# Prefix key stage with squares summed on TensorE, gates two units behind, casts held back; scan products grouped by kind

### What does this kernel compute?

```python
xn = rmsnorm(x, ln1_w)                      # x * rsqrt(mean(x*x) + eps) * w
k = xn @ Wk * scaling
gk = log_sigmoid(xn @ Wkg1 @ Wkg2 + bkg2) / 16
...
def step(S, inp):                           # 16 heads, key 64, value 128
    qt, kt, vt, gt = inp
    S = S * exp(gt)[..., None] + kt[..., None] * vt[..., None, :]
    return S, einsum('bhk,bhkd->bhd', qt, S)
...
x = x + (silu(g) * norm(o)) @ Wo            # then the SwiGLU MLP, the norm, the FFN, the norm
```

### Which lines change?

The squares of the prefix pieces no longer go through VectorE's accumulator: TensorE multiplies each bf16 square by a bf16 matrix of 1/2048 and sums over a group in bank 7, and the 16 columns of the gate's first product are summed in bank 4 piece by piece too (pre_stat). These four matmuls per piece are issued six units ahead. The first group's units 0 to 3 do their key products piece by piece. The gate product of unit n is issued behind the key product of unit n+2 and the transposition of unit n behind that of n+5; ScalarE and VectorE handle pieces ten units ahead of the scan, where it was eight. Four buffers hold squares, where it was two. Four of the casts of Wk wait for piece 4, those of xtm for pieces 12 and 18, and the others for piece 25. In the scan, the four products with VV come first and then the four with the state, where they alternated.

```diff
@@ -456,9 +458,14 @@
                     in_=Wkg1.ap().rearrange("(dk p) n -> p dk n", p=128)).then_inc(*S.dma("cgp"))
         e.dma_start(out=wkg2[:, :], in_=wkg2_d[:, :]).then_inc(*S.dma("cgp"))
         for i in range(8):
+            if i == 4:
+                e.wait_ge(*S.at("xs", ("p", 4)))
             e.dma_start(out=XX[1][:, i * 2048:(i + 1) * 2048], in_=Wk[i, :, :]).then_inc(*S.dma(f"wk{i}"))
+        e.wait_ge(*S.at("xs", ("p", 12)))
         xtm_load(0)
+        e.wait_ge(*S.at("xs", ("p", 18)))
         xtm_load(1)
+        e.wait_ge(*S.at("xs", ("p", 25)))
         for i in range(6):
             ring_load(("q", 0, i))
         wv_load(0, 0)
...
@@ -530,7 +537,7 @@
         e.wait_ge(*S.all("of"))
 
     def sync_program(e):
-        for dst, src in ((onesf, onesfc), (actc, actcc), (ln1, ln1_d), (ident, identc), (mask, maskc),
+        for dst, src in ((onesb, onesbc), (actc, actcc), (ln1, ln1_d), (ident, identc), (onesf, onesfc), (mask, maskc),
                          (ones128, ones128c), (ln2, ln2_d), (bg, bgc_d)):
             e.dma_start(out=dst[:, :], in_=src[:, :]).then_inc(*S.dma("csp"))
         for n in range(32):
...
@@ -723,30 +730,67 @@
 
         e.wait_ge(*S.all("csp"))
         e.wait_ge(*S.all("cgp"))
-        for g in range(4):
-            e.wait_ge(*S.at("acc", ("p", 8 * g + 7)))
-            stat(7, ("pms", g), [accp[:, 0:512], accp[:, 512:1024]])
-            e.wait_ge(*S.at("xs", ("p", 8 * g + 7)))
-            p = bank(4, ("pz1", g))
-            for dk in range(PC):
-                k = e.matmul(p[0:16, 0:512], wkg1[:, dk * 16:(dk + 1) * 16], xs(g, dk), start=dk == 0, stop=dk == PC - 1)
-            k.then_inc(*S.up("mm", ("pz1", g)))
-            for p8 in range(8):
+        def pre_stat(n):
+            g, j = divmod(n, 8)
+            if j == 0:
+                bank(7, ("pms", g))
+                bank(4, ("pz1", g))
+            e.wait_ge(*S.at("sqx", ("p", n)))
+            for i in range(2):
+                k = e.matmul(pb[7][:, 0:512], onesb[:, :], sqp(n % 4)[:, i * 512:(i + 1) * 512],
+                             start=n % 8 + i == 0, stop=j == 7 and i == 1)
+            k.then_inc(*S.up("mm", ("pms", g) if j == 7 else ("pst", n)))
+            e.wait_ge(*S.at("xs", ("p", n)))
+            for i in range(2):
+                dk = 2 * j + i
+                k = e.matmul(pb[4][0:16, 0:512], wkg1[:, dk * 16:(dk + 1) * 16], xs(g, dk), start=dk == 0, stop=dk == PC - 1)
+            if j == 7:
+                k.then_inc(*S.up("mm", ("pz1", g)))
+
+        def pre_key_part(g, p8, dk):
+            o = p8 * 2048 + dk * 128
+            return e.matmul(pb[p8 % 4][:, 0:512], XX[1][:, o:o + 128], xs(g, dk), start=dk == 0, stop=dk == PC - 1)
+
+        for j in range(8):
+            pre_stat(j)
+            for p8 in range(4):
+                if j == 0:
+                    e.wait_ge(*S.at(f"wk{p8}"))
+                    bank(p8, ("pk", 0, p8))
+                pre_key_part(0, p8, 2 * j)
+                k = pre_key_part(0, p8, 2 * j + 1)
+                if j == 7:
+                    k.then_inc(*S.up("mm", ("pk", 0, p8)))
+        def pre_gate(n):
+            g, p8 = divmod(n, 8)
+            if p8 == 0:
+                e.wait_ge(*S.at("pb4", ("pz1", g)))
+            p = bank(5, ("pz", g, p8))
+            e.matmul(p[:, 0:512], wkg2[0:32, p8 * 128:(p8 + 1) * 128],
+                     zr[0:32, (g % 2) * 512:(g % 2 + 1) * 512], start=True,
+                     stop=True).then_inc(*S.up("mm", ("pz", g, p8)))
+
+        for n in range(32):
+            g, p8 = divmod(n, 8)
+            if n >= 4:
                 if g == 0:
                     e.wait_ge(*S.at(f"wk{p8}"))
-                p = bank(p8 % 4, ("pk", g, p8))
+                elif p8 == 0:
+                    e.wait_ge(*S.at("xs", ("p", 8 * g + 7)))
+                bank(p8 % 4, ("pk", g, p8))
                 for dk in range(PC):
-                    o = p8 * 2048 + dk * 128
-                    k = e.matmul(p[:, 0:512], XX[1][:, o:o + 128], xs(g, dk), start=dk == 0, stop=dk == PC - 1)
+                    k = pre_key_part(g, p8, dk)
                 k.then_inc(*S.up("mm", ("pk", g, p8)))
-                if p8 == 0:
-                    e.wait_ge(*S.at("pb4", ("pz1", g)))
-                p = bank(5, ("pz", g, p8))
-                e.matmul(p[:, 0:512], wkg2[0:32, p8 * 128:(p8 + 1) * 128],
-                         zr[0:32, (g % 2) * 512:(g % 2 + 1) * 512], start=True,
-                         stop=True).then_inc(*S.up("mm", ("pz", g, p8)))
-                if 8 * g + p8 >= 3:
-                    pre_transpose(*divmod(8 * g + p8 - 3, 8))
+            if 8 <= n + 6 < 32:
+                pre_stat(n + 6)
+            if n >= 2:
+                pre_gate(n - 2)
+            if n >= 5:
+                pre_transpose(*divmod(n - 5, 8))
+        pre_gate(30)
+        pre_gate(31)
+        pre_transpose(3, 3)
+        pre_transpose(3, 4)
         for p8 in range(5, 8):
             pre_transpose(3, p8)
         for u in range(32):
...
@@ -793,10 +837,11 @@
             p = bank(4 + g4 % 2, ("oo", h, c, g4))
             for q, hd in enumerate(four(g4)):
                 e.matmul(p[:, q * 128:(q + 1) * 128], VV[:, c * 2048 + hd * 128:c * 2048 + (hd + 1) * 128],
-                         pm(g4 % 2)[:, q * 128:(q + 1) * 128], start=True, stop=False)
+                         pm(g4 % 2)[:, q * 128:(q + 1) * 128], start=q == 0, stop=False)
+            for q, hd in enumerate(four(g4)):
                 p8, ps = hd // 2, (hd % 2) * 64
                 k = e.matmul(p[:, q * 128:(q + 1) * 128], S_bf[ps:ps + 64, p8 * 128:(p8 + 1) * 128],
-                             dd(c, DG)[ps:ps + 64, p8 * 128:(p8 + 1) * 128], start=False, stop=True)
+                             dd(c, DG)[ps:ps + 64, p8 * 128:(p8 + 1) * 128], start=False, stop=q == 3)
             k.then_inc(*S.up("mm", ("oo", h, c, g4)))
 
         def turn(h, c):
...
@@ -1014,7 +1059,7 @@
         def square_piece(key, src, dst, landed, prev):
             e.wait_ge(*landed)
             if prev is not None:
-                e.wait_ge(*S.at("acc", prev))
+                e.wait_ge(*prev)
             e.activation(dst, src, AF.Square).then_inc(*S.up("sqx", key))
 
         def softplus(key, dst):
...
@@ -1029,8 +1074,13 @@
             e.wait_ge(*S.at(f"pb{i}", key))
             e.activation(dst, dst, AF.Exp, scale=-0.5).then_inc(*S.up("root", key))
 
+        def pre_freed(n):
+            if n < 0:
+                return None
+            return S.at("mm", ("pms", n // 8) if n % 8 == 7 else ("pst", n))
+
         def pre_square(n):
-            square_piece(("p", n), xst(n % 4), sqp(n % 2), S.at(f"xp{n % 4}", ("p", n)), ("p", n - 2) if n >= 2 else None)
+            square_piece(("p", n), xst(n % 4), sqp(n % 4), S.at(f"xp{n % 4}", ("p", n)), pre_freed(n - 4))
 
         def pre_decay(g, p8):
             r = rb(p8 % 2, 0, 512)
...
@@ -1043,7 +1093,7 @@
                    pb[6].bitcast(BF16)[:, 0:512].rearrange("p (a b) -> p a b", a=4)).then_inc(*S.evac(6))
 
         e.wait_ge(*S.all("csp"))
-        for j in range(8):
+        for j in range(10):
             pre_square(j)
         for g in range(4):
             e.wait_ge(*S.at("mm", ("pms", g)))
...
@@ -1057,6 +1107,8 @@
             for p8 in range(8):
                 n = 8 * g + p8
                 key = ("p", g, p8)
+                if n + 10 < 32:
+                    pre_square(n + 10)
                 e.wait_ge(*S.at("mm", ("pz", g, p8)))
                 if n >= 2:
                     e.wait_ge(*S.at("scan", ("p", *divmod(n - 2, 8))))
...
@@ -1066,15 +1118,13 @@
                     pre_decay(*divmod(n - 1, 8))
                 if n >= 3:
                     pre_turned(*divmod(n - 3, 8))
-                if g < 3:
-                    pre_square(n + 8)
         pre_decay(3, 7)
         for p8 in range(5, 8):
             pre_turned(3, p8)
         for u in range(32):
             if 1 <= u < 17:
                 n = u - 1
-                prev = (0, n - 2) if n >= 2 else ("p", 30 + n)
+                prev = S.at("acc", (0, n - 2)) if n >= 2 else pre_freed(31)
                 square_piece((0, n), xst(n % 2), sqp(n % 2), S.at(f"xp{n % 2}", (0, n)), prev)
             if u in (13, 23):
                 g = 0 if u == 13 else 1
...
@@ -1262,6 +1313,8 @@
                 k = e.tensor_scalar(dst(2 * j + i), src[:, i * 512:(i + 1) * 512], ln1[:, 2 * j + i:2 * j + i + 1], None,
                                     ALU.mult)
             k.then_inc(*S.up("xs", key))
+            if acc is None:
+                return
             e.wait_ge(*S.at("sqx", key))
             if j == 0:
                 e.tensor_copy(acc, sq).then_inc(*S.up("acc", key))
...
@@ -1271,11 +1324,9 @@
 
         def pre_piece(n):
             g, j = divmod(n, 8)
-            if j == 0 and g >= 1:
-                e.wait_ge(*S.at("mm", ("pms", g - 1)))
-                if g >= 2:
```

(14 more changed lines are left out.)

### Where does the old version spend its time?

How to read it: one execution, slowest core, us unless ns; L and a number is a source line. 1 busy time by engine, 2 the same in 40 slices (tenths; PEclk the granted TensorE clock), 3 DMA queues, 4 the chain that set the end, 5 groups by cost and what they waited for, 6 DMA issues and landing times.

```text
span 5420.3 us, 64804 instructions; the slowest of 8 cores (5402.8 to 5420.3 us)
## 1 busy us (share of the span) xinstructions
PE 5046.7 (93%) x23356; PEld 2295.7 (42%) x23826; DVE 2400.3 (44%) x3267; ACT 883.2 (16%) x1323; POOL 284.5 (5%) x526
## 2 busy tenths in 40 slices
PE   3799988699889999999999999989999999999997
PEld 1344443244434444444444444434444444444443
DVE  4764475535744332222343222378766772211124
ACT  3520165202631000000100000010000001000000
POOL 1000000000000000000000000000000000000000
PEclk9899988899889999999999999999999999999998
DMA  8152834837259977677787667678776774422354
GB/s 165 55 117 35 173 81 90 210 66 170 60 134 218 193 169 156 152 171 159 164 194 165 157 146 160 152 229 266 242 226 215 252 244 141 137 78 78 112 158 150
DMA packets 270457, 845.57 MB, mean 156 GB/s; under 512 B 32416, under 2 KB 32544, under 8 KB 270144
## 3 DMA queue, kind: packets, MB, share of 16 engines
q1 hardware_dynamic: 196224, 585.38, 34.1%
q0 software_dynamic: 73920, 256.02, 27.4%
HBM read 931.59 MB, written 127.93 MB: 195 GB/s over the span
## 4 chain that ended last, share of the span: by engine, by line
PE 85%; DVE 5%; DMA 5%; ACT 3%; issue 2%; SPq 0%; DVEq 0%; ACTq 0%
PE pb L714 53%; PE pb L964 11%; PE pb L985 6%; PE pb L1002 6%; PE pb L856 4%; DMA TMP<-xm 2%; DMA TMP<-x1d 1%; PE pb L761 1%; DMA TMP<-xp 1%; PE pb L699 1%; PE pb L740 1%; DVE TMP L1415 1%; DVE TMP L1270 1%; DVE TMP L1304 1%; PE pb L798 0%
## 5 line engine op out<-in xcount | busy, mean ns | idle before, releaser
L714 PE MATMUL pb<-XA,ring 128*128 128x512 bf16 x6511 | 1453.7, 383 | 30.6 <-DVE TMP L1609 13.7
L714 PE MATMUL pb<-XB,ring 128*128 128x512 bf16 x6513 | 1452.0, 382 | 10.1 <-issue 3.3
L714 PEld LDWEIGHTS pb<-XA,ring 128*128 128x128 bf16 x6656 | 654.2, 99 | 819.1 <-issue 51.5
L714 PEld LDWEIGHTS pb<-XB,ring 128*128 128x128 bf16 x6656 | 653.8, 99 | 796.9 <-issue 27.7
L1644 DVE SCALAR_TENSOR_TENSOR ring<-TMP,thr,ring 128x1024 bf16<-128x1024 f32 (+1 forms) x272 | 340.8, 1253 | 30.1 <-DVE ring L1642 2.3
L1629 DVE TENSOR_TENSOR VV<-pb,VV 128x512 bf16<-128x512 f32 x128 | 88.1, 688 | 557.3 <-PE pb L714 553.8
L1364 DVE TENSOR_REDUCE gcol<-TMP 128x1 f32<-128x1024 f32 x186 | 220.2, 1212 | 175.2 <-DMA TMP<-fw3T 107.3
L1629 DVE TENSOR_TENSOR QK<-pb,QK 128x512 bf16<-128x512 f32 x128 | 88.2, 689 | 425.8 <-PE pb L714 425.7
L714 PE MATMUL pb<-QK,ring 128*128 128x512 bf16 x1001 | 236.5, 396 | 39.6 <-DVE TMP L1484 32.6
L1217 ACT ACTIVATE VV<-pb 128x512 bf16<-128x512 f32 x128 | 76.4, 597 | 1173.9 <-PE pb L714 1173.8
L1642 DVE TENSOR_SCALAR ring<-TMP,thr 128x1024 bf16<-128x1024 f32 (+1 forms) x272 | 199.3, 733 | 104.8 <-DMA TMP<-fw2T 74.3
(11 more groups left out here) (200 smaller groups left out, 4304.4 us busy)
## 6 DMA issues: line engine op xcount, KB each, us to landing
ring<-W POOLq DMA_DIRECT2D x240, 512.0 KB, 6.6
TMP<-fw2T SPq DMA_DIRECT2D x176, 512.0 KB, 6.7
TMP<-fw3T SPq DMA_DIRECT2D x160, 512.0 KB, 6.4
TMP<-fw1T SPq DMA_DIRECT2D x98, 512.0 KB, 6.7
q12d<-ring SPq DMA_DIRECT2D x88, 512.0 KB, 6.9
ring<-q12d SPq DMA_DIRECT2D x88, 512.0 KB, 3.7
ring<-q3d SPq DMA_DIRECT2D x64, 512.0 KB, 3.6
XB<-fw1T SPq DMA_DIRECT2D x39, 512.0 KB, 8.5
```

The lines of the kernel that those rows point to most:

```text
L714: k = e.matmul(p[:, 0:512], w[:, dk * 128:(dk + 1) * 128], src(dk), start=dk == 0, stop=dk == PC - 1)
```

### How fast was the old version?

| what | value |
|---|---|
| median, lowest, highest of 3 runs | 5443.44, 5419.74, 6318.15 us |
| the profiled execution: its time, its span | 5421.82, 5420.3 us |
| TensorE, VectorE, ScalarE busy | 93%, 44%, 16% of the span |
| granted TensorE clock, mean of the core | 0.971 |
| first matmul; first product of the mt stage (L761) | 64.2; 289.3 us |
| one scan (L1304) to the next inside a group | 5.8 us (169.52, 175.34) |
| one key product (L740, 16 matmuls) | 3.63 us |
| TensorE waiting for the accumulator (L699 <- L1270) | 96.4 us in 5 waits, the longest 64.2 |
| granted clock, 63 to 121, 121 to 181, 181 to 241 us | 0.92, 0.87, 0.87 |

### What was predicted before the run?

The prediction took the serial round trip through four key banks to bound the prefix key stage: 5420 + 85 (round trip) + 25 (clock) - 35 (scan grouping) - 5 (earlier loads) = 5490 us, range 5410 to 5560.

### Faster or slower?

Change in run time: +2.3%.

The changed kernel is 2.3% slower: ratio 1.0226 to the kernel before, 95% interval 1.013 to 1.032, so that it is slower beyond the noise, by somewhere between 1.3% and 3.2%. It took 5554.11 and 5554.70 us, the kernel before 5419.74 and 5443.44 us.

What follows compares the result with a forecast made beforehand.

Steps and rivals of the forecast that it cites:

- the round trip: Prefix key stage: with four key banks each unit becomes a serial round trip, 10.7 us a unit; stage ends 85 us later.
- the slack: Prefix key stage: if only work counted, VectorE needs 4.6 us a unit and group-end stalls go, about 60 us less.
- the price of the clock: Prefix key stage: the 5.5 us gap may halve the granted clock, 1.8 us a unit, up to 48 us, 25 counted.
- the drain: End of the prefix key stage: 16 us for the last unit and its drain.
- the grouping: Scan: eight products grouped by kind save about 0.7 us; 64 groups give 45 us, of which about 35 count.
- earlier loads for the mixing stage: Mixing stage: may win 5 us from earlier loads.

### Why the prediction had the direction and the mechanism, and missed the size

**The cause of the result.** The forecast was 5490 us, 1.3% slower; the 5554 us measured lie inside its range (5410 to 5560), close to the upper end, and the change is nearly twice the one forecast. The kernel became 2.3% slower (interval 1.3% to 3.2%) because the gate product of a prefix unit was moved two units behind its key product while there are still only four key banks. The key product of unit m needs the bank of unit m-4, which is freed behind the scan of unit m-3, whose gate product now stands directly ahead of key product m in TensorE's order. Each unit so became one serial chain of 6.17 us (gate, three ScalarE operations, scan, two multiplications) on top of the key and statistics products; TensorE waited 156.7 us for the bank in the stage, and with 5.46 us idle in every unit it ran most of the work in between at half clock. With the gate and the transposition each one unit less behind, and all else of the change kept, the prefix stage ended at 231 to 241 us instead of 437 to 445 (287 to 292 before) and the kernel took 5344 to 5351 us, 1.5% less than before the change. That one run shows the cause, and that the change with this one distance mended is a gain.

**Right: the round trip.** The prediction named this chain as what would happen to the slack and put it at 6.3 us; it measured 6.17. It put a unit at 10.7 us at full clock; with the wait filled by repeated transpositions a unit took 10.68 us. It put the start of unit 4 at 74 us; it measured 69.6. From the key product of unit 4 to that of unit 31 it counted 284.4 us at full clock; with the wait filled it was 288.7 us, of which 4.5 us are the first two units, still at low clock, so 284.2 us at full clock. That the key product of unit 31 started there at 359.4 us, where 358 was forecast, is partly luck: an earlier start and two slow units cancel.

**Wrong: the price of the clock, the step that failed.** The prediction saw that the gap of 5.5 us may halve the clock, priced it at 1.8 us a unit, up to 48 us in all, and counted 25. It measured 67 us: from the key product of unit 4 to that of unit 31 took 351.3 us in the changed kernel and 288.7 us with the wait filled, 62.6 us less, and the latter still has 4.5 us of low clock in its first two units. Where the 1.8 us come from the prediction does not say. It is about what a stall at a group end cost in the kernel before: the four f32 matmuls behind one took 3.65 to 3.75 us, and 1.88 us where they had not waited. Those stalls were 10.4 to 10.8 us long and three in number; the 8 us that the prediction gives them are 32.2 us shared over four waits, of which the fourth, 0.5 us, lies in the mt stage. In the changed kernel the clock stayed low for longer: 21 of the 28 key products took 6.1 to 6.6 us, mostly at 1.2 GHz (a matmul every 0.43 us), where 3.6 us is full speed, and such a unit took up to 13.6 us against 10.7, so 2.9 us. Seven recovered earlier (4.9 to 5.7 us), which brings the mean to 2.5 us for 27 units. Why the clock recovers sooner in some units than in others stays open. And the prediction counted about half of a possible cost, where the gap stood in every unit. (The Trainium skill, TensorE: Matmul & The Clock Gate, "HAM oscillation — how this bites in real kernels", describes a kernel whose short groups of matmuls each start cold because of the wait ahead of them; the 21 key products agree with that.)

**Also short: the drain.** From the start of the last key product to the next stage 16 us were counted; it was 22.6 us (420.85 to 443.45). The last key product alone took 2.7 us more at low clock (6.24 us to the next product, 3.54 with the wait filled), and behind it TensorE waits 12 us in six places, ahead of the last two gates and of four of the last transpositions.

**Wrong in size: the grouping.** 45 us of TensorE time in the scan, of which 35 were to count. Eight products did go from 1.28 to 0.65 us, which is 40 us in 64 groups, but the scan became only 21.5 us shorter (889.3 to 867.8 us on the mean of the cores), and exactly as much longer again with the old order put back. TensorE waits in the scan more than before once it is faster: on one core of each kernel, for ScalarE ahead of the product that updates the state 27.1 us before and 39.2 us after, ahead of the variance product 6.4 and 19.6 us. With the old order put back in the changed kernel these two waits are 27.1 and 6.4 us again. They take up 25 us of the 40, and the waits ahead of the products with VV give 3 us back; the few us that are left over are not placed.

**Wrong: earlier loads for the mixing stage.** 5 us were counted; the stage took 123 us before and after. The holds on the casts paid elsewhere: without them unit 4 starts at 94.3 us instead of 69.6, and the kernel took 5573 us instead of 5554.

**The sum.** Forecast +85 +25 -35 -5 = +70 us; measured +154 for the prefix stage, -22 for the scan and 0 for the mt stage: +132. The stage's 154.2 are the forecast 85.1 at full clock, 67.1 for the clock, 6.6 for the drain, less 4.4 for the earlier start, which is 154.4. The clock alone, 67 us where 25 were counted, accounts for 42 of the 62 us by which the forecast was short, the lost part of the grouping for 13, the loads for 5.

### What carries over to other kernels?

Slack between engines is bounded by the buffers between them: before a consumer's trigger is moved n units back, follow the chain from that trigger to the release of the buffer that the next producer needs, and count the units in between; at zero the pipeline is a serial loop. If such a loop leaves TensorE idle for some 5 us in every unit of 10 us, as here, price the work between the gaps at 1.2 GHz nearly throughout, not at a quick recovery. Group matmuls of equal row count, but credit only what the waits around them do not take up.

### What did the runs show of the hardware?

- With a wait of 5.46 us in each unit, 21 of 28 key products ran mostly at half clock and none at full; with 3.0 us, stretches of units at full clock (10.68 us) and at half clock (13.6 us) took turns; with 1.22 us none was at half clock after the first two (the four cores without the 0.81).
- A granted clock of 0.81 held on two cores of each die while the other two had 1.00, with TensorE busy for over 57 of 60 us in the stretches at 0.81.
- A change between matmuls of 128 and of 64 rows puts 0.16 us between starts, where two of one kind of 128 columns start 0.06 us apart; adding to a part of the bank written by the matmul just before costs nothing beside it (0.16 us with it and without it).
